# Routing a mixture inside its projection, in groups of six and four tiles, with a row selection moved beside the gathers

### What does this kernel compute?

```python
def ffn0(x):                                  # x: layer norm of X, 1250 x 512
    logits = x @ switch_w.T + switch_b        # 1250 x 16
    probs = softmax(logits)
    route_probs, routes = max(probs), argmax(probs)
    oh = one_hot(routes, 16)
    pos = take(cumsum(oh, axis=0), routes) - 1     # place of a token in its expert's list
    keep = pos < capacity                          # 93
    buf = zeros(16, capacity, 512).at[routes, pos].set(x)
    y = einsum('ecd,efd->ecf', buf, expert_w) + expert_b
    gathered = y[routes, min(pos, capacity - 1)]
    return where(keep, gathered, x) * route_probs

x = x + gnn0(norm(x))     # edges, ends in update_atoms
x = x + ffn0(norm(x))     # project + switch before, switch alone after
x = x + gcn(norm(x))      # starts in lift
x = x + ffn1(norm(x))
```

### What does the change do?

`project` is gone and its work stands in the first block of `switch`. A tile is normalised once, into XH, and transposed from there. TensorE runs two tiles ahead with the transposes. Experts are picked and counted in two groups: tiles 0 to 5 during the projection of the later tiles, tiles 6 to 9 behind it. The running sum over the tiles is one scan instruction for each group. The scatters of a group start when its places are known. The aggregation of moments moves into the loops that make them. The `sel` times A matmuls move from beside the scatters to behind the expert matmuls, and the two passes over each of their three results move from the expert loop into `lift`, which uses other PSUM banks for its own `sel` products.

```diff
+HALVES = ((0, 6), (6, 10))
@@ update_atoms
-                    dve.bn_stats(P["stats"][:, t, :], X[:, t, :])
+                    dve.bn_stats(P["stats"][:, t, :], X[:, t, :]).then_inc(S["st_ok"], 1)
+
+                def joined(t):
+                    dve.wait_ge(S["st_ok"], t + 1)
+                    dve.bn_aggr(P["mv"][:, t, :], P["stats"][:, t, :]).then_inc(S["mv_ok"], 1)
...
+                    if t >= 2:
+                        joined(t - 2)
@@ switch, first block, gpsimd
-                pool.wait_ge(S["to_ok"], 1)
                 pool.wait_ge(P["zeros0"], 16)
-                for t in range(NT):
-                    pool.indirect_dma_start(out=xb, ...toi[:, t:t + 1]..., in_=XH[:, t, :], in_offset=None)
+                for b, (t0, t1) in enumerate(HALVES):
+                    pool.wait_ge(S["to_ok"], b + 1)
+                    for t in range(t0, t1):
+                        pool.indirect_dma_start(out=xb, ...toi[:, t:t + 1]..., in_=XH[:, t, :], in_offset=None)
@@ vector
+                def place(b):
+                    t0, t1 = HALVES[b]
+                    m, at = t1 - t0, slice(t0, t1)
+                    turned = lambda q: PS[0:TN, q, 0:m * NX].rearrange("p (t e) -> p e t", e=NX)
...
+                    dve.wait_ge(S["cum_mm"], b + 1)
+                    step(dve.tensor_copy(own, turned(7)))
+                    step(dve.tensor_tensor_scan(out=flat(run), data0=flat(first_t[b][:, :, :]), data1=flat(own), initial=0.0, op0=ALU.mult, op1=ALU.add))
+                    step(dve.tensor_tensor(own, run, own, ALU.subtract))
+                    step(dve.tensor_tensor(c, turned(6), own, ALU.add))
+                    if b:
+                        n0 = HALVES[0][1] - HALVES[0][0]
+                        step(dve.tensor_tensor(c, c, run_t[0][:, :, n0 - 1:n0].broadcast_to([TN, NX, m]), ALU.add))
+                    step(dve.tensor_tensor(oh[:, at, :], oh[:, at, :], cum[:, at, :], ALU.mult))
+                    step(dve.tensor_reduce(out=pos[:, at], in_=oh[:, at, :], axis=AX.X, op=ALU.add))
...
+                    dve.tensor_copy(toi[:, at], t1_[:, at]).then_inc(S["to_ok"], 1)
+
+                normal()
...
+                for t in range(NT):
+                    taken(t)
+                    if t + 1 == HALVES[0][1]:
+                        choose(0)
+                    if t == HALVES[0][1] + 1:
+                        place(0)
+                choose(1)
+                place(1)
@@ tensor
-                pe.matmul(PS[0:TN, 0, 0:NT * NX], P["before"][0:TN, 0:TN], o, start=True, stop=True)
-                pe.matmul(PS[0:TN, 1, 0:NT * NX], P["ones"][0:TN, 0:TN], o, start=True, stop=True).then_inc(S["cum_mm"], 1)
-                for q, n in enumerate((500, 500, 250)):
-                    for t in range(NT):
-                        ins = pe.matmul(PS[0:NS, 5 + q, 0:n], P["sel"][:, t, :].bitcast(F32), A[:, t, 500 * q:500 * q + n], start=(t == 0), stop=(t == NT - 1))
+                turn(0)
+                turn(1)
+                pe.wait_ge(sw_in, 32)
+                for t in range(NT):
+                    logits(t)
+                    if t + 2 < NT:
+                        turn(t + 2)
+                    if t == HALVES[0][1]:
+                        counts(0)
+                counts(1)
@@ switch, second block
-                    if e < 3:
-                        residual(e, (500, 500, 250)[e])
...
+                    if t >= 2:
+                        joined(t - 2)
@@ tensor, behind the experts and the degrees
+                for q, n in enumerate((500, 500, 250)):
+                    for t in range(NT):
+                        ins = pe.matmul(PS[0:NS, 5 + q, 0:n], P["sel"][:, t, :].bitcast(F32), A[:, t, 500 * q:500 * q + n], start=(t == 0), stop=(t == NT - 1))
+                ins.then_inc(S["sel_mm"], 1)
+                pe.wait_ge(S["sel_mm"], 1)
@@ lift
-                for t in range(NT):
-                    step.mark(dve.bn_aggr(mv[:, t, :], stats[:, t, :]))
-                step.wait()
...
+                    if t < 3:
+                        residual(t, (500, 500, 250)[t])
```

More of the change, by code:

```diff
@@ L555, in update_atoms @@
 def update_atoms(nc, P, A, X, agg, PS, rows, we, win, ew):
-    with Stage(nc, P, "upd", "wv_mm wv_ok wa_ok turned sT_ok o1_mm xv_ok abs_ok exp_ok ln_ok h_ok o2_mm x_ok pool fl_ok seen rank iota_ok") as st:
+    with Stage(nc, P, "upd", "wv_mm wv_ok wa_ok turned sT_ok o1_mm xv_ok abs_ok exp_ok ln_ok h_ok o2_mm x_ok pool fl_ok seen rank iota_ok st_ok mv_ok") as st:
         S = st.S
@@ L793, in pick_first @@
[L793 to L800, removed]
@@ L803, in places, with switch @@
[L803 to L818, removed]
+def switch(nc, P, A, X, XH, PS, lg, sww, swbb, sw, swb, sw_in, we, win, ew, eb, xb, yb, dis):
+    with Stage(nc, P, "sw", "deg deg_mm sq sq_ok sel_mm near_ok asum dve rev_ok oh_ok cum_mm var_ok std_ok xh_ok turned xs_ok mm lg_ok first_ok st_ok mv_ok sub_ok exp_ok to_ok eb_in xT xT_ok y_mm y_ok g_ok") as st:
@@ L824, in switch @@
         gin = [st.kept_sem(f"gin{r}") for r in range(NT)]
-        rev, oh, cand, cum = st.sb("rev", [TN, NT, NX]), st.sb("oh", [TN, NT, NX]), st.sb("cand", [TN, NT, NX]), st.sb("cum", [TN, NT + 1, NX])
-        mx, ms, prob, pos, rt, keep, t0, t1 = [st.sb(n, [TN, NT]) for n in "mx ms prob pos rt keep t0 t1".split()]
-        dg, dr, near = st.sb("dg", [TN, NT]), st.sb("dr", [TN, NT]), st.sb("near", [NS, 500], F32R)
+        rev, oh, cand, cum = st.sb("rev", [TN, NT, NX]), st.sb("oh", [TN, NT, NX]), st.sb("cand", [TN, NT, NX]), st.sb("cum", [TN, NT, NX])
+        mx, ms, prob, pos, rt, keep, t0_, t1_ = [st.sb(n, [TN, NT]) for n in "mx ms prob pos rt keep t0 t1".split()]
+        spans = [t1 - t0 for t0, t1 in HALVES]
+        own_t, run_t, first_t = [[st.sb(f"{n}{m}", [TN, NX, m]) for m in spans] for n in ("own", "run", "first")]
+        mv, var, rstd, rtmp = P["mv"], st.sb("var", [TN, NT]), st.sb("rstd", [TN, NT]), st.sb("rtmp", [TN, NT])
+        xs = st.sb("xs", [128, 2, KC * TN])
+        dg, dr = st.sb("dg", [TN, NT]), st.sb("dr", [TN, NT])
         tok, toi, fri = st.sb("tok", [TN, NT]), st.sb("toi", [TN, NT], I32), st.sb("fri", [TN, NT], I32)
@@ L834, in _ @@
             def _(sp):
+                sp.dma_start(sww[:, :, :], sw).then_inc(sw_in, 16)
+                sp.dma_start(swbb[:, :], swb.broadcast_to([TN, NX])).then_inc(sw_in, 16)
                 for r in range(4):
@@ L865, in _, with normal @@
[L865 to L870 removed]
+                def normal():
+                    step(dve.tensor_scalar(var[:, :], mv[:, :, 1], 1e-5, None, ALU.add))
+                    dve.sem_inc(S["var_ok"], 1)
+                    dve.wait_ge(S["std_ok"], 1)
+                    step(dve.reciprocal(rstd[:, :], rstd[:, :]))
+                    step(dve.tensor_tensor(rtmp[:, :], rstd[:, :], rstd[:, :], ALU.mult))
+                    step(dve.tensor_tensor(rtmp[:, :], rtmp[:, :], var[:, :], ALU.mult))
+                    step(dve.tensor_scalar(rtmp[:, :], rtmp[:, :], -0.5, 1.5, ALU.mult, ALU.add))
+                    step(dve.tensor_tensor(rstd[:, :], rstd[:, :], rtmp[:, :], ALU.mult))
+                    for t in range(NT):
+                        dve.tensor_scalar(XH[:, t, :], X[:, t, :], mv[:, t, 0:1], rstd[:, t:t + 1], ALU.subtract, ALU.mult).then_inc(S["xh_ok"], 1)
@@ new lines, in taken, with choose @@
+                def taken(t):
+                    dve.wait_ge(S["mm"], t + 1)
+                    dve.tensor_tensor(lg[:, t, :], PS[0:TN, 2 + t % 4, 0:NX], swbb[:, :], ALU.add).then_inc(S["lg_ok"], 1)
+                def choose(b):
+                    t0, t1 = HALVES[b]
+                    m, at = t1 - t0, slice(t0, t1)
+                    wide = lambda a: a[:, at].rearrange("p (t a) -> p t a", a=1).broadcast_to([TN, m, NX])
+                    dve.wait_ge(S["lg_ok"], t1)
+                    step(dve.tensor_reduce(out=mx[:, at], in_=lg[:, at, :], axis=AX.X, op=ALU.max))
+                    step(dve.tensor_tensor(cand[:, at, :], lg[:, at, :], wide(mx), ALU.is_ge))
+                    step(dve.tensor_tensor(cand[:, at, :], cand[:, at, :], rev[:, at, :], ALU.mult))
+                    step(dve.tensor_reduce(out=ms[:, at], in_=cand[:, at, :], axis=AX.X, op=ALU.max))
+                    dve.tensor_tensor(oh[:, at, :], rev[:, at, :], wide(ms), ALU.is_equal).then_inc(S["oh_ok"], 1)
+                    dve.wait_ge(S["oh_ok"], b + 1)
+                    step.mark(dve.tensor_scalar(rt[:, at], ms[:, at], -1.0, float(NX), ALU.mult, ALU.add))
+                    step(dve.tensor_tensor(cand[:, at, :], lg[:, at, :], wide(mx), ALU.subtract))
+                    dve.sem_inc(S["sub_ok"], 1)
@@ new lines, in _ @@
+                normal()
+                for b in range(2):
+                    dve.memset(first_t[b][:, :, :], 1.0).then_inc(S["first_ok"], 1)
+                    dve.wait_ge(S["first_ok"], 2 * b + 1)
+                    dve.memset(first_t[b][:, :, 0:1], 0.0).then_inc(S["first_ok"], 1)
```

(85 more changed lines are left out.)

56 lines of the change are left out of this document (28 added, 28 removed).

### What does the profiler show before the change?

The page is one execution under the profiler, slowest core; times in us unless marked ns, Lnnn a source line. Parts: engine busy times, 40 slices in busy tenths (PEclk is TensorE's granted clock), DMA queues, the critical chain, the costliest instruction groups (busy, mean ns, idle before and its releaser), DMA issues. The chain is left out here.

```text
span 1133.6 us, 13123 instructions
## 1 busy us (share of the span) xinstructions
PE 804.5 (71%) x3451; PEld 572.0 (50%) x3452; DVE 567.3 (50%) x1326; ACT 217.9 (19%) x470; POOL 474.7 (42%) x429
## 2 busy tenths in 40 slices
PE   3544476613777777677878699188999799369994
PEld 2533365511555554445766244144766477359971
DVE  7864444414878888784454333533233336722222
ACT  3341222101222222221431000012111133111110
POOL 1777777775878777784100660401200003400000
PEclk9755555555988999998555899589999999679998
DMA  9222223325545555431820596320800302666502
GB/s 231 80 101 103 105 105 109 108 106 145 159 128 136 140 143 139 134 101 24 328 82 29 145 304 231 105 92 26 309 1 1 149 1 94 202 220 236 191 19 90
DMA packets 75776, 145.99 MB, mean 129 GB/s; under 512 B 17765, under 2 KB 43223, under 8 KB 72541
## 3 DMA queue, kind: packets, MB, share of 16 engines
q1 hardware_dynamic: 47289, 81.93, 22.4%
q0 software_dynamic: 22656, 44.21, 12.8%
q10 hardware_dynamic: 5748, 18.96, 5.0%
HBM read 94.97 MB, written 50.04 MB: 128 GB/s over the span
## 5 line engine op out<-in xcount | busy, mean ns | idle before, releaser
L184 POOL DMA_INDIRECT work<-hv_dram,we x176 | 208.9, 1187 | 62.2 <-issue 53.3
L178 POOL DMA_INDIRECT rec_dram<-we,posI x168 | 171.0, 1018 | 78.0 <-issue 40.2
L501 PE MATMUL PS<-we 128*125 128x500 bf16 x528 | 136.4, 370 | 70.5 <-DVE we L423 38.0
L505 PE MATMUL PS<-we 128*125 128x257 f32 x352 | 117.9, 420 | 28.1 <-DVE we L436 26.8
L501 PEld LDWEIGHTS PS<-we 128*125 128x125 bf16 x528 | 77.8, 150 | 113.7 <-DVE we L423 47.3
L470 PE MATMUL PS<-work 128*128 128x128 f32 x336 | 77.0, 413 | 56.5 <-DVE work L318 46.5
L470 PEld LDWEIGHTS PS<-work 128*128 128x128 f32 x336 | 71.4, 315 | 67.8 <-DVE work L318 54.1
L423 DVE TENSOR_SCALAR we<-iota_h,we 128x1250 bf16<-128x1250 f16 x176 | 93.4, 593 | 0.0
L505 PEld LDWEIGHTS PS<-we 128*125 128x125 f32 x352 | 58.1, 207 | 50.8 <-issue 35.8
L999 PE MATMUL PS<-we,sw_xbT 128*96 128x512 f32 x128 | 58.5, 602 | 0.1
L324 DVE TENSOR_TENSOR work<-PS,b2r 128x512 f32<-128x512 f32 x42 | 28.7, 684 | 58.9 <-PE PS L470 58.7
(11 more groups left out here) (363 smaller groups left out, 1389.6 us busy)
## 6 DMA issues: line engine op xcount, KB each, us to landing
we<-rec_dram SPq DMA_DIRECT2D x176, 130.0 KB, 2.2
we<-expert_w_d SPq DMA_DIRECT2D x16, 1024.0 KB, 13.7
xb<-zt SPq DMA_DIRECT2D x1, 9216.0 KB, 28.0
A<-xb SPq DMA_DIRECT2D x36, 256.0 KB, 3.1
mix_w<-w_d ACTq DMA_DIRECT2D x4, 2048.0 KB, 7.6
w1a<-w_d SPq DMA_DIRECT2D x1, 4096.0 KB, 12.4
A<-w_d SPq DMA_DIRECT2D x1, 4096.0 KB, 15.0
xb<-zt SPq DMA_DIRECT2D x1, 3072.0 KB, 11.2
```

Source lines behind the costliest of these rows:

```text
L178: pool.indirect_dma_start(out=rec_dram, out_offset=bass.IndirectOffsetOnAxis(ap=posI[:, k:k + 1], axis=0), in_=pl[:, g % 4, j, :], in_offs ...
L184: pool.indirect_dma_start(out=G[:, g % RG, j, :], out_offset=None, in_=hv_dram, in_offset=bass.IndirectOffsetOnAxis(ap=rec[:, g % RG, j, R ...
L501: pe.matmul(PS[0:TN, q3, 0:n3], oB[:, g % 4, j, 0:TN], oD[:, g % 2, j, 500 * q3:500 * q3 + n3], start=False, stop=True, skip_group_check=True)
L505: pe.matmul(PS[0:TN, 2, 250:507], oF[:, g % 4, j, :], M[:, g % 2, j, :], start=False, stop=True, skip_group_check=True).then_inc(S["agg_mm ...
```

### How fast was the old version?

| what | value |
|---|---|
| time, median of 3 | 1131.11 us (1130.49 to 1134.32) |
| profiled execution, its own time | 1135.32 us |
| profiled execution, its span | 1133.6 us |
| PE (TensorE matmul) busy | 804.5 us, 71% |
| DVE (VectorE) busy | 567.3 us, 50% |
| POOL (GpSimd) busy | 474.7 us, 42% |
| ACT (ScalarE) busy | 217.9 us, 19% |

### What did the forecast say?

Until the experts start, it saw one serial chain: TensorE's projection, VectorE's picking, counting and placing, then ten scatters. 1131.1 - 12.5 for the earlier first scatter + about 1 for later moments and close fit = 1119.5 us, range 1115 to 1125.

### Did it help?

The edit saved 1.0% of the run time.

| what | before | after |
|---|---|---|
| time, median | 1131.70 us (1130.49 to 1134.32, 4 runs) | 1122.65 us (1120.86 to 1123.10, 4 runs) |
| ratio after to before | | 0.9898, 95% interval 0.9864 to 0.9931 |
| profiled execution, its own time | 1135.32 us | 1122.46 us |
| profiled execution, its span | 1133.6 us | 1120.7 us |
| PE / DVE busy | 804.5 / 567.3 us | 806.3 / 564.6 us |

The medians are 9.1 us apart. The recorded ratio, 0.9898, is not the quotient of these two medians (that would be 0.9920). It stands for 11.5 us, with an interval of 7.8 to 15.4 us. The kernel is faster by about one per cent. Its busy times are almost the same: the change took waiting away, not work.

What follows compares the result with a forecast made beforehand.

Steps and rivals of the forecast that it cites:

- the first scatter comes 12.5 us earlier: Projection to scatters: tile 7's logits near 606.5, placing 3.5 us instead of 6.6, first scatter near 610 instead of 622.6.
- the second group's places are there before six scatters are issued, so the stream has no hole: Scatter stream: second group's places near 617, before six scatters at 1.6 us are issued; the stream keeps its 23 us.
- the `sel` matmuls gain nothing where they leave and are just hidden where they go: Beside the scatters, removing 22.2 us gains nothing; behind the degree matmuls, 23.3 us of room hides them by about one.
- the experts follow unchanged: Expert block: it starts about 12 us earlier and the experts behind it run as before.
- the way to the other side: Ahead of the selection TensorE's clock falls; it takes about twice 22 us, giving 1139 us; slower had chance 0.04.
- the later moments and the close fit cost about 1 us: Moved moment aggregation and the selection's narrow fit behind the degree matmuls: about 1 us added to the sum.

Runs made afterwards that it cites:

- 18 + 4 extra matmuls: Changed kernel plus matmuls with unused results: 18 behind the second pair of counting matmuls, 4 ahead of the expert block's first transposes; 1120.87 us, ratio 0.9871.

### Why was the prediction right in its sum, and where one step was off?

The prediction was 1119.5 us, 0.990 of the time before, with a range of 1115 to 1125. The changed kernel took 1122.65 us, a ratio of 0.9898 (0.9864 to 0.9931); repeated later it took 1123.50 us, a ratio of 0.9903. That the sum came out is in part luck: terms in it were missed in both directions, as the steps below show.

**The main cause.** The time fell because the first of the ten scatters starts 12.7 us earlier (28.9 us after the start of the projection instead of 41.7), and the expert block, which waits for the last of them to land, starts 13.3 us earlier. More than half of that is the grouping. With all ten tiles placed at once and everything else kept, the expert block came 8.6 us later again and the ratio was 0.9966 (0.9930 to 1.0002). The scan in place of small steps is worth 2.4 us at the expert block, by the trace alone, and the merged projection with the rest 2.2 us. The merged projection no longer pauses between its fifth and sixth tile: before, their logits were 5.2 us apart, where most neighbours are 2.4 us apart. The prediction took the projection to run at 2.4 us for each tile before as well and did not name this pause. At the end of the code that changed, where `xb` is filled with zeros behind `lift`, the changed kernel is 12.5 us ahead of the kernel before (12.9 in the repeat).

**Step: the first scatter comes 12.5 us earlier.** Right in its size, 12.7 us, but its two parts missed in opposite directions. The eighth tile's logits, which come just ahead of the placing, were ready 24.7 us after the start of the projection, where 25.5 were put. From the first copy of the placing to the first scatter it took 4.2 us, where 3.5 were put: 3.2 us of VectorE steps and 1.0 us until the scatter starts.

**Step: the second group's places are there before six scatters are issued, so the stream has no hole.** Right: they were written 3.2 us before the seventh scatter, the first that needs them. The stream from the first scatter to the expert block took 22.4 us, where it had taken 23.0. With all ten tiles at once it took 23.8, half of the difference in the issues and half in the time from the last issue to the expert block. VectorE's additions to X then run beside the second to fourth scatters, which took GpSimd 1.67 to 2.35 us each instead of 1.18. With two groups those additions run beside the sixth to ninth; the sixth took 1.18 us all the same, the others 1.65 to 1.69. The Trainium skill, "SBUF — State Buffer", section "SBUF: two separate sides", says that a VectorE instruction with two SBUF inputs contends with GpSimd instructions that read SBUF, and that a DMA issued from GpSimd has its descriptors made there. The additions have two SBUF inputs, and the longer issues are seen only beside them, though not every scatter beside them was longer; that this port is the reason no run here isolates.

**Step: the `sel` matmuls gain nothing where they leave and are just hidden where they go.** Right: they took 21.2 us and ended 2.5 us before VectorE's last work on the gathered rows. In the repeat they took 22.9 us and were hidden with 1.1 us to spare. What the prediction did not see is that leaving them behind the counting matmuls would now have cost time. With the scatters starting 12.7 us earlier, they end behind them: put back alone, they delayed the expert block by 2.9 us and the ratio was 0.9916, about 2 us more, within the intervals.

**Step: the experts follow unchanged. This one failed.** From the start of the expert block to the first bias addition it took 11.1 us instead of 9.1. Of the 2.0 us, 0.6 lie ahead of the first transposes, which came 3.3 us after the start of the block instead of 2.7; over the traces this varies from 2.7 to 3.4 us and its cause is open. The other 1.3 are the first expert, from its first transposes (7.8 us instead of 6.4), at a granted clock of 0.53, which is nearly all the lower level of 1.2 GHz. TensorE had been idle for 23 us, where before it had run the `sel` matmuls until 10 us ahead. With TensorE kept busy by extra matmuls right up to that point the clock stayed at 1.00 and the first expert took 5.0 us. But the loss is not fixed. In the repeat of the changed kernel the first expert took 6.7 us, and with the `sel` matmuls put back, only 3.4 us idle, it took 6.4 at a clock of 0.60. After 31.6 and 34.4 us of waiting, in the kernels with one group of ten tiles, it took 6.9 and 7.0, so the cost is not seen to grow with the wait. Both kernels pay for the lower clock there, before and after, and how much more the changed one pays lies between 0.3 and 1.3 us in two traces. The Trainium skill, "TensorE: Matmul & The Clock Gate", section "What's actually happening", puts it as "the default state is throttled, and activity releases the throttle". The traces agree as far as waits go: in all six traces in which TensorE waited just ahead of the first expert (3.4 to 34 us), it met the lower clock, and the clock rose to 1.00 in the work that followed. They show something beside it too: the clock also fell behind the degree matmuls, where TensorE had no wait (see the way to the other side).

**Step: the later moments and the close fit cost about 1 us.** They cost nothing that can be seen, so this term was 1 us too large and made up for part of the 2.0 us that the experts lost. The update of the atoms, where part of the aggregation now stands, became 0.5 us longer, the stretch from the degree matmuls to `lift` 0.5 us (0.2 to 1.2 over the traces of the kernels with the change in it), and `lift`'s first transposes came 1.0 us sooner behind its start (2.2 us instead of 3.2). With the residual passes inside it, `lift` took 52.1 us to the zero-fill, and 53.2 in the repeat, where it had taken 53.9: they fell into VectorE's idle time.

**The way to the other side** was that TensorE's clock falls ahead of the `sel` matmuls and they take twice their 21 us. In the trace of the changed kernel it did not happen: they follow the experts without a gap, and the granted clock was 1.00 from 697 to 720 us. In the repeat the clock did fall, to 0.57 over the 4 us from 699 on, though TensorE had no gap: ahead of it came the degree matmuls, 20 with one column each. It rose again within 4 us, and the `sel` matmuls took 22.9 us instead of 21.2, still hidden. The same dip is in the four other traces with the `sel` matmuls in this place. So the mechanism was real, and its price was 1.7 us and not 21; in either trace it was hidden.

What stays open: the difference between 12.5 us at the zero-fill in the trace and 9.1 us between the medians, or 11.5 by the ratio. The code ahead of and behind the changed part varies by 4 us and more from one execution to the next, and nothing of the difference is put down to the change.

### What carries over to other kernels?

A serial chain between two bulk stages (here: choose, count, place) can be hidden by cutting the batch so that the first part's chain runs under the stage before it, with the first part large enough that its transfers cover the chain of the second. When a transfer stream starts earlier, look again at whatever used to be hidden beside it, as it may become the last to end. For gains of one per cent, compare landmarks counted from a point just ahead of the change: here they repeated to 0.02 us on the route to the first scatter, while the whole times of one kernel spread over 10 us. Take more than one such point, as a lead can shrink and grow again: it was 13.3 us at the expert block, 10.7 at `lift` and 12.5 at the end of the code that changed.

### What did the runs show of the hardware that was not expected?

- The same code after the same idle time got its higher clock at different moments: the first expert took 7.8 us in one trace of the changed kernel and 6.7 us in another (23.3 and 22.6 us idle ahead of it), and 6.9 and 7.0 us after 31.6 and 34.4 us of waiting. Behind idle times of 3.3 and 3.4 us the work ran partly at the lower clock (granted clock 0.69 over 634.5 to 640 with 18 + 4 extra matmuls, 0.60 over 638 to 642 with `sel` put back). With idle times of at most 0.3 us, between extra matmuls of 500 columns, the clock stayed at 1.00.
- The clock can fall without a wait: in five of the six traces with the `sel` matmuls behind the degree matmuls (20 matmuls of one column in 2.2 us), it was 0.57 to 0.60 over 4 us close behind their start, with TensorE without a gap, and those matmuls took 22.9 us instead of 21.2.
- A scatter costs GpSimd 1.17 to 1.22 us by itself and 1.60 to 2.35 us beside VectorE additions of 125 x 512 elements from two SBUF tiles, but the first to overlap them took 1.18 to 1.22 us in every trace.
- From the end of the instruction that writes the places to the first scatter it took 0.96 us in every kernel with the change in it, and 0.38 us before. The order of the two waits ahead of the scatters differs and so does the way the signal is given; which of them matters was not tried.
